# Front of a four-batch network kernel cut by batch: earlier stores of the first head stack, and the magnitude bounds of batches 2 and 3 moved into attention

## The chip, the cores and the metric

The kernel runs on one core of one Trainium2 chip. The metric is the device time of one execution in microseconds; the kernel before takes 602.78 us (median of three runs, 601.86 to 604.3). Engines are named as the profile names them: PE multiplies matrices, PEld loads its weights, DVE is the vector engine, ACT the scalar engine, POOL is GpSimd, SP issues most transfers.

## What is computed

Four layers in a row on x of 4 batches x 512 tokens x 128 channels, each added to x after a layer norm: an attention with 16 heads of width 8, a routed feed-forward network (8 experts, 2 per token), a gated recurrence, and the feed-forward network again. Only the first concerns the change:

```
qkvgr = x_norm @ W.T                       # q, k, v (128 each), 16 gates
log_G = cumsum(log_sigmoid(gates), tokens)
S = Q K^T                                  # per head
Z = 2*log(|S| + 1e-7) + log(scale) + log_G[t] - log_G[s]   (causal)
P = exp(Z - rowmax);  y = (P V) / sum(P)
```

So a weight is (|S| + 1e-7)^2 times an exponential of a difference of gate sums. The kernel squares `|S|` on ACT and multiplies by the exponential on POOL.

## The kernel before, in words

There is no scheduler: every engine's program is written out by hand, runs in order, and waits on semaphores. A wait that is not yet met holds everything behind it on that engine.

**The front (before attention).** A norm is done for 8 tiles at a time (two batches): DVE takes statistics (`norm_stats_half`), POOL raises to the power -0.5 (`norm_root_half`, L172), DVE applies (L178). Per batch, PE turns the normed tiles (L242), ACT copies them (L251), PE projects q and k (L523) and values with gates (L529), ACT copies them out (`proj_scalar`). Per half (two batches) the gates go through `gates_scalar` (Abs, Exp, Ln on ACT, L580 to L582), `gates_vector` (L596 to L618), `gates_tensor` (prefix sums L541, turning of the three bf16 parts L552) and, per batch, `gate_rows_vector` (L623, L625).

**The bound.** q is scaled by a factor from the greatest |q| and |k| of its batch. `bound_vector` (L633) takes the maxima of each row of partitions on DVE, `bound_pool` (L497) reduces them over the partitions with POOL's all-reduce, `bound_scale_vector` (L639 to L644) makes the factor in six small operations. It is done for two batches at a time, twice, both times in the front.

**The stack.** q (scaled) and k are split into three bf16 parts (`parts_vector`, nine operations) and stored to memory (L435). `stack_sync` reads them back for 8 heads at a time into QS and KS (L444, L446), and `keys_sync` reads the gate rows of each group of 4 heads (L422) beside rows of ones (L418).

**Attention.** 64 heads, hh = 0 to 63, in groups G of 4, a batch is 4 groups. A group is 5 units; U counts all units. In unit U, PE makes two banks of scores (L742) and the gate differences of one head (L765, L767); DVE takes absolute values into A (L837); ACT makes the exponential E (L893) and the square (L884); POOL multiplies the two (L933). PE later sums with `vp` (L781) and `va` (L795), which ACT takes out (L903, L901). The rings are short: the scores of unit U wait for A of unit U-2; E of head hh waits for POOL's product of head hh-4; ACT issues E and the square of a unit in order, and behind unit 22 it waits for PE's sums of group 3. The parts of batch b+1 are made in the first units of batch b, and POOL makes `vp` of batch b+1 behind six heads of batch b (L685).

## Time and profile before

| | us |
|---|---|
| three runs | 602.78, 604.3, 601.86 |
| span of the profiled execution | 602.3 |
| PE busy | 470.7 (78%) |
| ACT busy | 334.9 (56%) |
| DVE busy | 334.1 (55%) |
| POOL busy | 305.8 (51%) |

The span is from the first to the last instruction of the profiled execution; the profile gives no other time for that execution, and the median of the runs lies 0.48 us above the span. The busy shares are averages over four layers of very different work. Front and first batch of attention, which the change touches, take the first 95 us or so. A row of a timeline has start, duration, engine, line, operation, output<-input, shapes, count; in square brackets stands how long the engine stood idle before it and what ended that.

### The profile page before, as it was taken

The page shows a single profiled execution, that of the slowest core. Times are in us where ns is not written, and L with a number is a line of the kernel's source. Part 1 is how long each engine was busy: PE and PEld are TensorE (multiplying, and loading weights), DVE is VectorE, ACT ScalarE, POOL GpSimd, SP SyncE. Part 2 cuts the span into 40 slices and gives each one's busy share as a digit, 9 for nine tenths or more (in the row PEclk, how much of TensorE's full clock was granted, in tenths as well). Part 3 has the DMA queues.
Part 4 walks back from the last instruction along what each step waited for, and adds up shares of the span by engine and source line. Part 5 has one row for each costly group of instructions (what it writes and reads, how often), then busy time and mean ns, then how long its engine had stood idle before and what let it go on. Part 6 is the DMA issues. An engine that isn't in the chain of part 4 may idle for free. (4 is left out here: it accounts for less than half of the span.)

```text
span 602.3 us, 11488 instructions
## 1 busy us (share of the span) xinstructions
PE 470.7 (78%) x3813; PEld 332.8 (55%) x3813; DVE 334.1 (55%) x786; ACT 334.9 (56%) x656; POOL 305.8 (51%) x323
## 2 busy tenths in 40 slices
PE   2745998889989688789885897994789876779891
PEld 1333575556556455457564575773457664457670
DVE  4747884875885898232561276746366737032121
ACT  1553895876796766635652355465356445334350
POOL 3102573564473326837637475743565842566651
PEclk9985695977798676899998799998799988798896
DMA  5065064153165910201311311112311112241213
GB/s 143 6 142 99 7 156 83 42 120 69 23 151 174 196 74 10 56 23 43 73 65 47 95 41 40 29 35 87 110 35 32 38 30 87 59 125 42 47 37 118
DMA packets 36563, 43.52 MB, mean 72 GB/s; under 512 B 5996, under 2 KB 31492, under 8 KB 36484
## 3 DMA queue, kind: packets, MB, share of 16 engines
q1 hardware_dynamic: 30620, 30.72, 20.1%
q0 software_dynamic: 5888, 12.07, 8.1%
q8 instruction: 34, 0.56, 0.4%
q14 instruction: 21, 0.17, 0.1%
HBM read 25.91 MB, written 15.86 MB: 69 GB/s over the span
## 5 line engine op out<-in xcount | busy, mean ns | idle before, releaser
L1295 POOL DMA_INDIRECT token_out<-ysb,id_out x92 | 93.6, 1017 | 112.0 <-ACT ysb L1454 88.1
L933 POOL TENSOR_TENSOR PP<-PP,E 128x512 f32<-128x512 f32 x64 | 82.3, 1287 | 96.3 <-ACT PP L884 96.1
L1514 DVE TENSOR_TENSOR hid<-silu,ps 128x352 f32<-128x352 f32 x92 | 47.8, 520 | 147.1 <-PE ps L1376 87.9
L837 DVE TENSOR_SCALAR A<-ps 128x1024 int32<-128x1024 int32 x80 | 96.7, 1221 | 29.0 <-PE ps L742 26.5
L1287 POOL DMA_INDIRECT tiled<-scaled_rows,id_in x92 | 91.5, 995 | 26.7 <-issue 24.0
L884 ACT ACTIVATE PP<-A,feps 128x1024 f32<-128x1024 f32 x80 | 91.9, 1149 | 15.9 <-DVE A L837 15.8
L1355 ACT ACTIVATE turned<-ps 128x512 f32<-128x512 f32 (+2 forms) x104 | 56.9, 547 | 73.1 <-PE ps L1343 49.7
L1389 PE MATMUL ps<-room,turned 128*128 x552 | 82.0, 287 | 18.1 <-ACT ysb L1454 15.6
L1373 PE MATMUL ps<-room,turned 128*128 x184 | 78.7, 511 | 17.8 <-ACT silu L1447 14.0
L1389 PEld LDWEIGHTS ps<-room,turned 128*128 128x128 f32 x552 | 72.5, 200 | 21.7 <-issue 21.6
L1376 PE MATMUL ps<-room,turned 128*128 x184 | 75.6, 495 | 0.0
L742 PE MATMUL ps<-QS,KS 102*128 102x128 bf16 (+2 forms) x448 | 60.9, 283 | 10.6 <-issue 6.1
L1447 ACT ACTIVATE silu<-ps 128x352 f32<-128x352 f32 x92 | 42.5, 462 | 38.3 <-PE ps L1373 30.4
L742 PEld LDWEIGHTS ps<-QS,KS 102*128 102x128 bf16 x448 | 38.3, 114 | 29.0 <-issue 18.1
L1339 PEld LDWEIGHTS ps<-ident,hid 128*128 128x128 f32 x276 | 36.8, 147 | 31.6 <-issue 20.7
L1339 PE MATMUL ps<-ident,hid 128*128 128x128 f32 x276 | 47.7, 284 | 4.7 <-issue 2.9
L1376 PEld LDWEIGHTS ps<-room,turned 128*128 128x128 f32 x184 | 37.7, 205 | 22.5 <-issue 4.9
L1454 ACT ACTIVATE ysb<-ps 128x128 f32<-128x128 f32 x92 | 25.5, 277 | 38.6 <-remote 20.3
L893 ACT ACTIVATE E<-ps 128x512 f32<-128x512 f32 x64 | 37.8, 591 | 10.4 <-PE ps L767 10.4
L1373 PEld LDWEIGHTS ps<-room,turned 128*128 128x128 f32 x184 | 30.1, 203 | 23.4 <-issue 23.1
L781 PE MATMUL ps<-PP,vp 128*9 128x128 f32 x768 | 33.4, 330 | 2.2 <-issue 2.2
L1343 PE MATMUL ps<-ident,tiled 128*128 128x128 f32 x92 | 27.0, 294 | 10.1 <-DMA tiled<-scaled_rows,id_in 9.0
(211 smaller groups left out, 651.7 us busy)
## 6 DMA issues: line engine op xcount, KB each, us to landing
QS<-parts SPq DMA_DIRECT2D x24, 192.0 KB
KS<-parts SPq DMA_DIRECT2D x24, 192.0 KB
parts<-room SPq DMA_DIRECT2D x32, 128.0 KB, 2.4
scaled_rows<-xT SPq DMA_DIRECT2D x8, 512.0 KB
yb<-token_out SPq DMA_DIRECT2D x8, 512.0 KB, 4.0
room<-in_L_ffn_w_dram SPq DMA_DIRECT2D x2, 1408.0 KB, 9.2
tiled<-scaled_rows,id_in POOLq DMA_INDIRECT x92
token_out<-ysb,id_out POOLq DMA_INDIRECT x92
```

Source lines behind the costliest of these rows:

```text
L742: return pe.matmul(bank[:, col:col + width], KS[:, slot, h, P * j:P * j + P], QS[:, slot, h, t0:t0 + width], start=True, stop=True)
L837: v.tensor_scalar(A[:, U % 3, :].bitcast(I32), ps[:, bank:bank + 2, :].rearrange("p k t -> p (k t)").bitcast(I32), 0x7fffffff, None, ALU.b ...
L884: a.activation(PP[:, G % 2, 2 * p:2 * p + 2, :].rearrange("p k t -> p (k t)"), A[:, U % 3, :], ACT.Square, bias=feps[:, G // NG:G // NG + ...
L933: g.tensor_tensor(w, w, E[:, hh % 4, :], MUL).then_inc(s_PD, 1)
L1287: g.indirect_dma_start(rows[:, J % ROWS, :], None, xs_d[m], bass.IndirectOffsetOnAxis(ap=id_in[:, m % 2, s:s + 1], axis=0)).then_inc(s_row ...
L1295: g.indirect_dma_start(yr_d[m], bass.IndirectOffsetOnAxis(ap=id_out[:, m % 2, s:s + 1], axis=0), ysb[:, J % OUTS, :], None).then_inc(s_ret ...
L1339: ins = pe.transpose(ps[:, BK_R, P * c:P * c + P], hid[:, J % 2, P * c:P * c + P], ident[:, :])
L1355: a.activation(turned[:, n % 2, c0:c1, :].rearrange("p c l -> p (c l)"), ps[:, BK_R, P * c0:P * c1], ACT.Copy).then_inc(s_t, 1)
L1373: pe.matmul(ps[:, BK_A, 0:HID], turned[:, n % 2, 3, :], w13[:, bass.ds(e, 1), 0, :].squeeze(1), start=True, stop=True).then_inc(s_AB, 1)
L1376: pe.matmul(ps[:, BK_B + J % 2, 0:HID], turned[:, n % 2, 3, :], w13[:, bass.ds(e, 1), 1, :].squeeze(1), start=True, stop=True).then_inc(s_ ...
L1389: ins = pe.matmul(ps[:, BK_Y, 0:P], turned[0:hw, n % 2, c, :], w2s[0:hw, bass.ds(e, 1), c, :].squeeze(1), start=(c == 0), stop=(c == len(H ...
L1514: v.tensor_tensor(hid[:, J % 2, 0:HID], silu[:, J % 2, :], ps[:, BK_B + J % 2, 0:HID], MUL).then_inc(s_hid, 1)
```

## The change

It does six things, all in the front and in the first 19 units of attention.

1. The norm goes batch by batch: `norm_stats`, `norm_root`, `norm_apply` with one semaphore per batch of x; the weights' transfer is issued behind batch 0 of x.
2. k is projected ahead of q; k's three parts are made and stored before the bound is known (`first_parts_vector(1)`), q's behind it.
3. The first stack is read for 4 heads instead of 8 (`first_stack_sync`), the other 4 follow; rows of ones are written by POOL (`key_ones_pool`), not by transfers.
4. Gates are done for batch 0 alone and then for batches 1 to 3 together (`GATE_UNITS`), instead of two and two. Values are copied in two operations a batch instead of four.
5. The bound is found for each batch alone. Batches 0 and 1 stay in the front. The maxima of batches 2 and 3 are taken in units 9 to 12, their all-reduces stand behind the products of heads 11 and 12 on POOL, and their factors are made on DVE in units 17 and 18.
6. DVE clears the two sum banks in units 1 and 2 instead of ahead of unit 0; PE's first scores wait no more for the cleared banks nor for the last gate row.

The core of the diff:

```diff
+        GATE_UNITS = ((0,), (1, 2, 3))
+        def first_stack_sync():
+            sp = nc.sync
+            sp.wait_ge(s_part, 4)
+            store_sync(0, 1)
+            sp.wait_ge(s_store, 16 * 5)
+            rows_of_sync(0, 0, 1, 0, GH, s_early)
+            sp.wait_ge(s_part, PARTS)
+            store_sync(0, 0)
+            sp.wait_ge(s_store, STORES)
+            rows_of_sync(0, 0, 0, 0, GH, s_early)
+            gates_sync(0)
+            ...
-        def bound_pool(hf):
+        def bound_pool(b):
             g = nc.gpsimd
-            g.wait_ge(s_mx, 4 * (hf + 1))
-            b2 = slice(2 * hf, 2 * hf + 2)
-            g.partition_all_reduce(...)
+            g.wait_ge(s_mx, 2 * (b + 1))
+            g.partition_all_reduce(mxa[:, b, :], mx[:, b, :], P, bass.bass_isa.ReduceOp.max).then_inc(s_mxa, 1)
+            g.wait_ge(s_mxa, b + 1)
+        LATE_BOUNDS = {9: (2, 0), 10: (2, 1), 11: (3, 0), 12: (3, 1)}
+        LATE_SCALES = {17: 2, 18: 3}
+        LATE_BOUNDS_POOL = {11: 2, 12: 3}
@@ heads_vector, in unit U
+                if U in (1, 2):
+                    ...
+                    v.memset(ps[:, (BK_OFF, BK_DIA)[U - 1], :], 0.0).then_inc(s_zb, 1)
+                if U in LATE_BOUNDS:
+                    bound_vector(*LATE_BOUNDS[U])
+                if U in LATE_SCALES:
+                    bound_scale_vector(LATE_SCALES[U])
@@ heads_pool, behind the product of head hh
                     g.tensor_tensor(w, w, E[:, hh % 4, :], MUL).then_inc(s_PD, 1)
                     prepare_heads_pool(hh)
+                    if hh in LATE_BOUNDS_POOL:
+                        bound_pool(LATE_BOUNDS_POOL[hh])
@@ tensor
-            for b in range(3):
+            for b in range(2):
                 turn_first_tensor(b)
                 proj_tensor(b)
+            gate_sums_tensor(0)
+            turn_first_tensor(2)
+            gate_turn_tensor(0)
+            proj_tensor(2)
             turn_first_tensor(3)
-            gates_tensor(0)
             proj_tensor(3)
-            gates_tensor(1)
+            gate_sums_tensor(1)
+            gate_turn_tensor(1)
             heads_tensor()
```

How POOL's instructions stand around heads 10 to 13, first in the kernel before (PP<-PP,E is the product of one head, vp the decayed values of batch 1):

```order
L933 TENSOR_TENSOR PP<-PP,E 128x512 [waits s_Q,s_E]
L685 TENSOR_TENSOR vp<-va,dec 128x144
L933 TENSOR_TENSOR PP<-PP,E 128x512 [waits s_Q,s_E]
L685 TENSOR_TENSOR vp<-va,dec 128x144
L933 TENSOR_TENSOR PP<-PP,E 128x512 [waits s_Q,s_E] x11
```

The last row is heads 12 to 22 in a row. The same place in the kernel after, from head 10 on (mxa<-mx is the all-reduce):

```order
L1025 TENSOR_TENSOR PP<-PP,E 128x512 [waits s_Q,s_E]
L762 TENSOR_TENSOR vp<-va,dec 128x144
L1025 TENSOR_TENSOR PP<-PP,E 128x512 [waits s_Q,s_E]
L544 ISA
L544 ISA mxa<-mx 128x2 [waits s_mx]
L762 ISA
L762 TENSOR_TENSOR vp<-va,dec 128x144 [waits s_mxa]
L1025 TENSOR_TENSOR PP<-PP,E 128x512 [waits s_Q,s_E]
L544 ISA
L544 ISA mxa<-mx 128x2 [waits s_mx]
L1025 ISA
L1025 TENSOR_TENSOR PP<-PP,E 128x512 [waits s_Q,s_E,s_mxa]
```

Two all-reduces now stand between the products of heads 11, 12 and 13, and each has a reload row ahead of it and one behind.

On DVE, the six rows of batch 2's factor stand behind the sums of unit 17 and ahead of A of unit 18, those of batch 3 ahead of A of unit 19. The first row of each six waits for its all-reduce.

PE in the front, in the kernel before (L541 the gate sums, L552 the turning of gates, L242 the turning of a batch, L523 its projection):

```order
L242 MATMUL ps<-ident,xh 128x128 [waits s_norm,s_xT]
L242 MATMUL ps<-ident,xh 128x128 x3
L541 MATMUL ps<-lg,tri 128x128 [waits s_const,s_lg]
L541 MATMUL ps<-lg,ones 128x128
L552 MATMUL ps<-identb,E 48x128 [waits s_wTc,s_const,s_g3]
```

This is behind the projection of batch 2: batch 3 is turned, then the gates of batches 0 and 1. In the kernel after:

```order
L589 MATMUL ps<-lg,tri 128x64 [waits s_const,s_lg]
L589 MATMUL ps<-lg,ones 128x64
L223 MATMUL ps<-ident,xh 128x128 [waits s_norm,s_xT]
L223 MATMUL ps<-ident,xh 128x128 x3
L603 MATMUL ps<-identb,E 48x128 [waits s_wTc,s_const,s_g3]
L603 MATMUL ps<-identb,E 48x128 x3
L570 MATMUL ps<-xT,WT 128x512 [waits s_qk,s_xT]
```

The gate sums of batch 0 now stand ahead of the turning and the projection of batch 2, directly behind the projection of batch 1.

## Rows read from the trace of the kernel before

**Rows 1.** Windows: busy time by engine, then TensorE's granted clock and DMA share.
```profile
40.00:49.00 9.00, 1.84 (x8) 1.29 (x8) 3.44 (x15) 6.10 (x12) 0.60 (x2) 0.57 0.67 116
...
90.00:108.00 18.00, 15.84 (x171) 9.74 (x160) 9.70 (x13) 11.60 (x17) 6.55 (x6) 0.62 0.36 70
```
**Rows 2.** Timeline of the front's start, and durations of two operations' tiles.
```profile
6.43 1.64 DVE L160 BATCH_NORM_STATS2 st<-xt 128x6 f32<-128x128 f32 x8 [6.43 <-DMA xt<-in_L_attn_a_x_dram]
...
9.11 1.67 POOL L172 TENSOR_TENSOR lnr<-lnv,mhalf 128x8 f32<-128x8 f32 x1 [5.86 <-DVE lnv L165]
...
10.82 2.75 DVE L178 TENSOR_SCALAR xh<-xt,mv,lnr 128x128 f32<-128x128 f32 x8 [1.86 <-POOL lnr L172]
...
DMA to landing us min/median/max: 2.7/3.5/4.0
...
L214 POOL TENSOR_TENSOR lnr<-lnv,mhalf x12: 1012/1042/1410, 126.4 to 478.6; 128x4 f32<-128x4 f32 x12
```
**Rows 3.** Timeline of POOL in the front.
```profile
16.09 1.65 POOL L172 TENSOR_TENSOR lnr<-lnv,mhalf 128x8 f32<-128x8 f32 x1 [3.37 <-DVE lnv L165]
23.79 0.39 POOL L497 PARTITION_ALL_REDUCE mxa<-mx  x1 [6.05 <-DVE mx L633]
...
31.53 0.14 POOL L480 IOTA iom<- 128x8 f32 x1 [6.84 <-issue]
...
39.91 0.39 POOL L497 PARTITION_ALL_REDUCE mxa<-mx  x1 [7.25 <-ACT z L573]
48.70 2.43 POOL L685 TENSOR_TENSOR vp<-va,dec 128x144 f32<-128x144 f32 x6 [8.40 <-ACT dec L588]
```
**Rows 4.** Timeline: last projection, last gates and the start of attention.
```profile
26.95 3.15 PE L523 MATMUL ps<-xT,WT 128*128 128x512 f32 x4 [3.41 <-ACT xT L251]
...
36.28 1.98 PE L523 MATMUL ps<-xT,WT 128*128 128x512 f32 x4
...
43.87 0.29 DVE L596 SCALAR_TENSOR_TENSOR lg<-z,az 128x128 f32<-128x128 f32 x1 [4.10 <-ACT az L582]
...
48.38 0.68 DVE L623 CAST room<-ps 48x512 bf16<-48x512 f32 x1
...
49.11 0.62 PE L552 MATMUL ps<-identb,E 128*48 128x128 bf16 x4 [0.78 <-DVE room L623]
...
54.67 1.23 DVE L837 TENSOR_SCALAR A<-ps 128x1024 int32<-128x1024 int32 x1 [1.26 <-PE ps L742]
```
**Rows 5.** Timeline of DVE: factor, parts, maxima, and units 9 to 11 and 14.
```profile
24.20 0.17 DVE L639 TENSOR_SCALAR mxa<-mxa 128x4 f32<-128x4 f32 x1 [0.73 <-POOL mxa L497]
...
25.42 0.48 DVE L655 TENSOR_SCALAR room<-room,fs 128x512 f32<-128x512 f32 x1
...
28.86 1.29 DVE L667 TENSOR_TENSOR room<-rest,room 128x512 bf16<-128x512 f32 x2
...
37.32 2.45 DVE L633 TENSOR_REDUCE mx<-room 128x1 f32<-128x512 f32 x4
...
73.63 3.55 DVE L837 TENSOR_SCALAR A<-ps 128x1024 int32<-128x1024 int32 x3
...
81.47 1.23 DVE L837 TENSOR_SCALAR A<-ps 128x1024 int32<-128x1024 int32 x1 [1.25 <-PE ps L742]
```
**Rows 6.** Timeline of attention from head 11's product to group 3's sums.
```profile
83.11 1.27 POOL L933 TENSOR_TENSOR PP<-PP,E 128x512 f32<-128x512 f32 x1 [0.20 <-ACT PP L884]
...
89.66 1.23 DVE L837 TENSOR_SCALAR A<-ps 128x1024 int32<-128x1024 int32 x1 [1.25 <-PE ps L742]
...
92.78 1.01 PE L742 MATMUL ps<-QS,KS 102*128 102x128 bf16 x6 [2.17 <-issue]
...
94.66 1.06 PE L742 MATMUL ps<-QS,KS 102*128 102x128 bf16 x6
...
96.83 0.60 ACT L893 ACTIVATE E<-ps 128x512 f32<-128x512 f32 x1 [0.29 <-PE ps L767]
...
102.07 2.75 PE L781 MATMUL ps<-PP,vp 128*9 128x128 f32 x48
```

More of the change, by code:

```diff
@@ L116, in build @@
         s_const = sem("s_const")
-        s_x = sem("s_x")
+        s_x = [sem(f"s_x{b}") for b in range(B)]
         s_w = sem("s_w")
@@ L414, in keys_sync @@
             if G < 2:
-                sp.wait_ge(s_vzp, 3 + G)
-                for r in range(GH):
-                    gates = gate_keys(G, r)[0:3].rearrange("p (n c) -> p n c", c=P)
-                    sp.dma_start(gates, bc(onesb[0:3, :].unsqueeze(1), [3, gates.shape[1], P])).then_inc(s_keys[G], 16)
+                sp.wait_ge(s_ones, G + 1)
             else:
@@ L450, in stack_sync, with stacked @@
             keys_sync(2 * n + 1)
+        def stacked(n):
+            half, b = n % 2, n // 2
+            return 16 * (7 * (b + 1) - (0 if half else 1))
         def const_pool():
@@ L475, in const_pool @@
             triangle(negmask, ALU.is_ge, NEG, 0, [[0, TB], [1, P]], -1)
-            norm_root_half(1)
+            for b in range(1, B):
+                norm_root(0, b)
             bound_pool(0)
+            key_ones_pool(False)
             part1(trib, 1.0)
@@ L600, in gates_vector @@
-            v.tensor_copy(Gt[:, b2, 0, :], own[:, :, 0])
-            link(v.tensor_copy(Ct[:, b2, 1, :], whole[:, :, 0]))
+            v.wait_ge(s_gp, u + 1)
+            own, whole = (ps[:, 6, o:o + n].rearrange("p (b t h) -> p b t h", b=nb, t=TB) for o in (0, n))
+            v.tensor_copy(Gt[:, bs, 0, :], own[:, :, 0])
+            link(v.tensor_copy(Ct[:, bs, 1, :], whole[:, :, 0]))
             for i in range(2, TB):
-                link(v.tensor_tensor(Ct[:, b2, i, :], Ct[:, b2, i - 1, :], whole[:, :, i - 1], ADD))
@@ new lines, in gates_vector @@
+            v.tensor_tensor(Gt[:, bs, 1:TB, :], Ct[:, bs, 1:TB, :], own[:, :, 1:TB], ADD).then_inc(s_gt, 1)
+            v.wait_ge(s_gt, u + 1)
+            if u:
+                v.wait_ge(s_gTp, 1)
+            left = az[:, t].rearrange("p (b i) h -> p b i h", b=nb)
+            parts = G3[:, 0:nb]
+            link(v.tensor_copy(parts[:, :, :, 0, :], Gt[:, bs]))
+            link(v.tensor_tensor(left, Gt[:, bs], parts[:, :, :, 0, :], SUB))
+            link(v.tensor_copy(parts[:, :, :, 1, :], left))
@@ new lines, in first_parts_vector @@
+        def first_parts_vector(n):
+            v = nc.vector
+            pt = part[:, 0]
+            done = 0 if n else 4
+            if n == 0:
+                v.tensor_scalar(qk[:, 0, 0, :], qk[:, 0, 0, :], fs[:, 0:1], None, MUL).then_inc(s_part, 1)
+                done += 1
+                v.wait_ge(s_part, done)
+            v.tensor_copy(pt[:, n, 0, :], qk[:, n, 0, :]).then_inc(s_part, 1)
+            v.wait_ge(s_part, done + 1)
+            v.tensor_tensor(rest[:, n, :], qk[:, n, 0, :], pt[:, n, 0, :], SUB).then_inc(s_part, 1)
+            v.wait_ge(s_part, done + 2)
+            v.tensor_copy(pt[:, n, 1, :], rest[:, n, :]).then_inc(s_part, 1)
+            v.wait_ge(s_part, done + 3)
+            v.tensor_tensor(pt[:, n, 2, :], rest[:, n, :], pt[:, n, 1, :], SUB).then_inc(s_part, 1)
@@ L881, in square_scalar @@
             a.wait_ge(s_A, U + 1)
+            if p == 0 and G % NG == 0:
+                a.wait_ge(s_fs, G // NG + 1)
             if G >= 2 and p == 0:
@@ L1753, in _ @@
             sp.wait_ge(s_fill, 64)
-            for n in range(2 * B):
+            first_stack_sync()
+            for n in range(1, 2 * B):
                 if n == 2 * B - 1:
@@ L1785, in _ @@
             proj_scalar(0)
-            proj_scalar(1)
             gates_scalar(0)
-            proj_scalar(2)
-            proj_scalar(3)
+            values_scalar(0)
+            for b in range(1, B):
+                proj_scalar(b)
+                values_scalar(b)
             gates_scalar(1)
```

293 lines of the change are left out of this document (162 added, 131 removed).

## The prediction

> **What bounds the kernel now.** I read the stage windows first. Ahead of attention no engine is full: from 40 to 49 us PE is busy 1.84 us of 9, ACT 6.10, DVE 3.44, POOL 0.60, and PE's granted clock is 0.57 [rows 1]. So the front is a chain of waits. The timeline gives its last part: the log of the gates of batches 2 and 3 reaches DVE at 43.87, PE has turned a first batch of them for DVE to cast at 48.38, turns the next at 49.11, and the first absolute value of attention starts at 54.67 [rows 4]. The stack of heads does not wait last there: its reads are long issued. Attention is then a ring of PE, DVE, ACT and POOL, in which each engine runs in order and at most a few units ahead. It is paced by whichever stands last; at unit 20 by a transfer (PE's scores of group 4 start at 92.78 after 2.17 us of idling), from there to the end of group 3's sums by PE itself, which works without a gap at a clock of 0.62 [rows 1, 6].
>
> POOL's timeline has the thing that decides this case. At L480 a plain iota comes after 6.84 us in which POOL waited for nothing that the profile shows. Ahead of this iota stands one of the reload rows. The first all-reduce comes after 6.05 us and the second after 7.25, each with a reload ahead of it, though there a semaphore came too [rows 3].
>
> **The front, step by step.** Batch 0 of x lands 3.5 us after its issue at 0.8, so at 4.3. Statistics took 2.7 us for 8 tiles (6.43 to 9.11), so 1.3 for 4; the root of 4 columns takes 1.04; DVE meanwhile does batch 1's statistics, to some 7.8; four applications at 0.345 end at 9.2, where the four first tiles were ready at 12.2 before (10.82 + 4 x 0.345) [rows 2]. The first projection is 3.0 us earlier.
>
> That gain is mostly spent. POOL has its last root at 14.6 instead of 17.7 and, one reload later, the all-reduce of batch 0 at 20.7 instead of 23.8 [rows 3]. From there the factor takes 1.2 (24.20 to 25.42) and q's parts 2.6 (0.48, and half of the rest to 30.15) [rows 5], so DVE comes to the gates of batch 0 at 25.0. PE now has the sums of these gates ahead of turning batch 2, so it stands from the end of batch 1's projection until 25, and again until the gates can be turned at 28.2. The projection of batch 2 starts at 28.5, later than the 26.95 of before. Batch 3 follows at 33.2 to 34.9, instead of 36.28, as PE projects at its high or its half clock (1.98 or 3.15 us for the same four matmuls) [rows 4]. ACT copies and the three table loads behind it are as before, so the logs reach DVE at 41.0 to 42.7, 1.2 to 2.9 us earlier than 43.87.
>
> Behind the logs the chain is longer. Three batches are in it instead of two: half as much again in the sums (0.5) and the ten small DVE operations (0.5), so the first cast comes 5.5 us behind the log instead of 4.5. Two more rounds of turn and cast follow at 1.4 each (0.68 + 0.62 + gaps), then 1.0 for the last row, 0.9 for the differences, and batch 1's factor, 1.3 with some room to 1.8, since POOL works beside it. Sum 11.5 to 12.0 against 10.8 (43.87 to 54.67, with the cleared banks, which leave this chain). Attention's first absolute value thus comes between 2.2 us earlier and at the same time; I take 1.0. The bounds: 3.0 earlier, if all of the first shift survives, and 1.0 later, if batch 3 isn't projected earlier at all.
>
> What is taken off the transfers (early stores of k, a stack of 4 heads, ones by POOL) I cost at nothing: gate rows of batch 3 are on DVE and PE behind all of it, and PE reaches its first scores only after turning them. By my times the last piece of the early stack is issued near 35 us. POOL has three more reloads (6.84, 6.05, 6.84), 1.1 of constants and six vp (2.43) [rows 3] between the all-reduce at 20.7 and attention, and a wait for batch 3's projection in them; it ends near 48 and is hidden too. If that cover were gone, its end would have to pass 52.
>
> **Late maxima.** Four reductions at 0.61 (2.45/4) join DVE in units 9 to 12, where three absolute values stand in a row without a gap (3.55 us); DVE's first slack behind them is 1.25 us, at unit 14 [rows 5]. Of 2.4 us, 1.2 are then left on the way to unit 13 and head 11's product. The bounds are 0 and 2.4.
>
> **Late all-reduces.** Head 11's product ended at 84.4 (83.11 + 1.27) [rows 6]; now at 84.4 - 1.0 + 1.2 = 84.6. From here POOL does, with nothing to run beside it: reload 6.05, all-reduce 0.39, reload 6.84, vp 0.41 (2.43/6), head 12's product 1.27, reload 6.05, all-reduce 0.39 [rows 3, 6]. That is 21.4, to 106.0. DVE stands meanwhile: it waits in unit 17 for the first of these and in unit 18 for the second; behind that is the absolute value of unit 19. The factor takes 1.3 with its start [rows 5], the absolute value 1.23, so it ends at 108.6; before it ended at 90.9. PE's scores of unit 21 need it. They began at 94.66 and now begin at 108.6, so 14.0 us later (the 2.17 us that PE stood for the transfer are hidden in this). From there PE paces as before to the end of the sums at 104.8 [rows 6], now 118.8.
>
> The other way round the ring is hidden behind that: POOL reloads again until 112.8, multiplies head 13 by 114.1, and E of head 17 starts there instead of at 96.83, 17.3 late. But ACT had slack there, since it stood for PE's sums at 104.8. Its two units end at 116.5, before 118.8, and POOL has caught up by head 19.
>
> The reload into the all-reduce's library has no row of its own. Its upper bound is 6.05 in the row nearest (7.25 in the other), its lower one is 0. I take 6.05: the reduction started only 0.31 us behind the maxima, which doesn't exclude a shorter one. The reload back has 6.84 in a row with nothing else in it, and at most 8.40 where vp waited [rows 3].
>
> [...]
>
> Sum: 602.3 (span) + 14.0 = 616.3; the median of the runs lay 0.5 above the span, so 617.
>
> **The rivals.**
> - One-way cost. Only the reload back to ordinary operations is dear; the one into the all-reduce is short (0.5). Then the second reduction ends at 95.0, unit 19's absolute value at 97.6 and PE is 2.9 late instead of 14.0: 605.7. For it: nothing but semaphores that came near both reductions. Against: 6.84 for the same kind of row in the other direction.
> - Not slower: the reloads are taken up by POOL's own waits. POOL idles between heads (0.20 before head 11 [rows 6], longer where PE paces), and if its sequencer could load while the engine waits or computes, only the front's 1.0 remains, and the late maxima vanish in the 2.17 us for the transfer: 601.8. It decides if a reload exposes less than the four heads of slack, some 8 us for all four. Against: at L480 nothing hid it, though POOL's queue held the reload right behind two short operations. With the whole 3 us of the front it would be 599.8.
> - Heavier. Both directions at their upper bounds (7.25 twice, 8.40 once on the path to unit 19) add 4.0: 621. With a front that gains nothing or loses 1.0, up to 623.
>
> **How the numbers follow.** My forecast 0.80, the one-way cost 0.05, the hidden reloads 0.06 (0.02 of it with the front's full gain), the heavier case 0.09. A measurement of this kernel tells about 0.5% (3 us) from no change. The forecast's own range is 613 to 620 (front +-2, maxima 0 to 2.4, reloads +-1). For 8 in 10 with the unknown reload I take 610 (the reload into the reduction at 4 instead of 6.05, both of them, and a front better by 2) to 622. Slower holds the forecast, the heavier case and half of the one-way cost: 0.92; the same 0.05; faster 0.03.
>
> **What would show it.** Right: POOL idle for 6 us or more at four places between the products of heads 11 and 13; DVE standing some 18 us in all in units 17 and 18; PE's granted clock low in that stretch; scores of unit 21 near 109; the first absolute value at 53 to 54. Each of head 16 to 19's products close behind the last. Wrong: those four gaps under 2 us, or attention starting before 51 us, which would mean that the gates of batches 1 to 3 don't end the front; or the late stages shorter by as much as the stall is long, which would mean slack that I haven't seen.

## The result, and the profile after

| | before | after |
|---|---|---|
| runs side by side, us | 603.54 median (601.86 to 611.1, 4 runs) | 617.04 median (614.79 to 627.11, 4 runs) |
| ratio | | 1.0245, 95% interval 1.0184 to 1.0306 |
| span of the profiled execution | 602.3 | 613.0 |
| product of head 0 starts | 57.6 | 53.3 |
| product of head 11 starts | 83.1 | 79.1 |
| product of head 13 starts | 87.7 | 111.9 |
| product of head 20 starts | 110.3 | 122.8 |
| product of head 63 (the last) starts | 247.3 | 257.0 |
| from there to the end of the span | 355.0 | 356.0 |

The kernel after is slower by 2.45%. (Its run of 627.11 us was a disturbed one and is not in the ratio; without it the median is 615.35.) The profiled run took 614.79 us at a span of 613.0, so 1.8 us lie outside the span, and not the 0.48 of the table ahead of the prediction, which set a median beside another run's span.

The table has the whole case: attention starts four microseconds earlier, loses 28 between heads 11 and 13 (32.8 instead of 4.6), and has 12 of these back by head 20. Read first the page's totals and its slices, where the stall shows as one digit. The page of the kernel after, busy time and slices (each digit is a fortieth of the span, here 15.3 us):

```profile
PE 470.9 (77%) x3813; PEld 330.9 (54%) x3813; DVE 336.8 (55%) x800; ACT 334.4 (55%) x644; POOL 311.4 (51%) x331
...
PE   4648970898897778779888698996598876779791
...
POOL 5214621665464423937546475753664852566541
PEclk9885785877987956989999698997598999797996
```

PE's work is the same to 0.2 us. It has a 0 in the seventh slice, 92 to 107 us, and POOL has a 1 beside it: PE worked 0.25 us there, and from 96 to 104 no engine but POOL did anything (windows below). The timeline of POOL, kernel after (columns as in [rows 3]; the rows answer to those of [rows 3] and [rows 6]):

```profile
19.08 0.37 POOL L544 PARTITION_ALL_REDUCE mxa<-mx  x1 [5.52 <-issue]
...
29.47 0.23 POOL L527 IOTA iom<- 128x8 f32 x1 [7.53 <-issue]
...
36.91 0.37 POOL L544 PARTITION_ALL_REDUCE mxa<-mx  x1 [6.25 <-issue]
...
46.30 2.44 POOL L762 TENSOR_TENSOR vp<-va,dec 128x144 f32<-128x144 f32 x6 [6.85 <-issue]
...
79.12 1.28 POOL L1025 TENSOR_TENSOR PP<-PP,E 128x512 f32<-128x512 f32 x1 [0.58 <-ACT PP L977]
87.03 0.37 POOL L544 PARTITION_ALL_REDUCE mxa<-mx  x1 [6.63 <-issue]
96.29 0.42 POOL L762 TENSOR_TENSOR vp<-va,dec 128x144 f32<-128x144 f32 x1 [8.89 <-issue]
...
104.03 0.37 POOL L544 PARTITION_ALL_REDUCE mxa<-mx  x1 [6.08 <-issue]
111.88 9.62 POOL L1025 TENSOR_TENSOR PP<-PP,E 128x512 f32<-128x512 f32 x7 [7.48 <-issue]
```

Between the products of heads 11 and 13 stand four gaps, 6.63, 8.89, 6.08 and 7.48 us, 29.1 in all, and each is put down to nothing that the profile shows ("issue"). They stand where the four reload rows stand in POOL's order; that the gaps come with these rows is shown by no_reload below. In the front, where all-reduces and ordinary work also alternate, there are four more of 5.5 to 7.5. The "x7" in the last row is POOL working off the heads 13 to 19 without a break: the first of them lay ready, and ACT made E of heads 17 to 19 meanwhile.

What the others did meanwhile, from the timelines of DVE, ACT and PE in the kernel after:

```profile
87.50 0.17 DVE L699 TENSOR_SCALAR mxa<-mxa 128x2 f32<-128x2 f32 x1 [4.60 <-POOL mxa L544]
...
104.43 0.17 DVE L699 TENSOR_SCALAR mxa<-mxa 128x2 f32<-128x2 f32 x1 [14.65 <-POOL mxa L544]
```
```profile
106.76 1.03 PE L826 MATMUL ps<-QS,KS 102*128 102x128 bf16 x6 [14.75 <-DVE A L920]
...
114.53 1.50 PE L869 MATMUL ps<-PP,vp 128*9 128x128 f32 x48
```
```profile
113.23 0.60 ACT L986 ACTIVATE E<-ps 128x512 f32<-128x512 f32 x1 [3.82 <-POOL PP L1025]
```

The same wait goes round: DVE stands for the maxima (4.60 and 14.65), PE for DVE's absolute value (14.75), and ACT's E of head 17 for POOL's product of head 13 (113.23, where it was 96.83 in [rows 6]). The sums of group 3 end at 116.0 where they ended at 104.8. They took 1.50 us where they took 2.75 [rows 6]: the clock is the reason, granted at 1.00 here (114.5 to 116.0) and at 0.50 there (102.0 to 104.8). Windows of 4 us over the same stretch, first before, then after (columns as in [rows 1]):

```profile
88.00:92.00 4.00, 2.61 (x76) 1.83 (x68) 1.63 (x2) 3.92 (x7) 2.96 (x3) 1.00 0.62 129
92.00:96.00 4.00, 3.22 (x21) 1.95 (x21) 1.86 (x3) 1.78 (x3) 0.57 (x1) 0.56 0.79 145
96.00:100.00 4.00, 4.00 (x22) 2.79 (x20) 2.48 (x3) 3.29 (x6) 2.56 (x2) 0.50 0.61 107
100.00:104.00 4.00, 4.00 (x52) 2.52 (x54) 2.29 (x4) 1.54 (x2) 1.27 (x1) 0.50 0.01 3
```
```profile
96.00:104.00 8.00, 0.00 (x0) 0.00 (x0) 0.00 (x0) 0.00 (x0) 1.65 (x2) 0.50 0.00 0
104.00:112.00 8.00, 5.24 (x30) 3.65 (x31) 6.26 (x12) 2.67 (x3) 0.49 (x2) 0.51 0.00 1
112.00:120.00 8.00, 5.65 (x112) 3.76 (x109) 4.23 (x6) 6.77 (x11) 8.00 (x7) 1.00 0.01 4
```

In the kernel before PE stood for 2.17 us at unit 20 [rows 6] (the profile has it waiting for the transfer of gate rows into QS, L448) and then worked from 92 to 104 at the low level of its clock (0.52 in the mean): the old kernel has a slow stretch of its own in just this place. The stall of the new one lies over it.

### The profile page after: what moved, and what is told of

It reads as the page before. It is cut to its first block and busy times, and to the rows that moved or that the text cites. A ratio compares the mean times of both kernels' runs of the same rounds, so it can differ in the third digit from the quotient of the medians.

```text
span 613.0 us, 11507 instructions
## 1 busy us (share of the span) xinstructions
PE 470.9 (77%) x3813; PEld 330.9 (54%) x3813; DVE 336.8 (55%) x800; ACT 334.4 (55%) x644; POOL 311.4 (51%) x331
## 3 DMA queue, kind: packets, MB, share of 16 engines
q1 hardware_dynamic: 30572, 30.70, 18.9%
## 5 line engine op out<-in xcount | busy, mean ns | idle before, releaser
L1389 POOL DMA_INDIRECT token_out<-ysb,id_out x92 | 95.0, 1033 | 113.2 <-ACT ysb L1548 87.6
L1449 ACT ACTIVATE turned<-ps 128x512 f32<-128x512 f32 (+2 forms) x104 | 56.9, 547 | 76.3 <-PE ps L1437 42.7
L1483 PEld LDWEIGHTS ps<-room,turned 128*128 128x128 f32 x552 | 71.4, 197 | 19.2 <-issue 19.2
L826 PE MATMUL ps<-QS,KS 102*128 102x128 bf16 (+2 forms) x448 | 58.4, 274 | 24.2 <-DVE A L920 23.9
L826 PEld LDWEIGHTS ps<-QS,KS 102*128 102x128 bf16 x448 | 36.4, 111 | 42.8 <-DVE A L920 23.4
L1433 PEld LDWEIGHTS ps<-ident,hid 128*128 128x128 f32 x276 | 36.9, 148 | 36.4 <-issue 22.1
L869 PE MATMUL ps<-PP,vp 128*9 128x128 f32 x768 | 30.6, 314 | 1.8 <-issue 1.8
```

Of the source, the lines that this page charges most:

```text
L826: return pe.matmul(bank[:, col:col + width], KS[:, slot, h, P * j:P * j + P], QS[:, slot, h, t0:t0 + width], start=True, stop=True)
L1389: g.indirect_dma_start(yr_d[m], bass.IndirectOffsetOnAxis(ap=id_out[:, m % 2, s:s + 1], axis=0), ysb[:, J % OUTS, :], None).then_inc(s_ret ...
L1433: ins = pe.transpose(ps[:, BK_R, P * c:P * c + P], hid[:, J % 2, P * c:P * c + P], ident[:, :])
L1449: a.activation(turned[:, n % 2, c0:c1, :].rearrange("p c l -> p (c l)"), ps[:, BK_R, P * c0:P * c1], ACT.Copy).then_inc(s_t, 1)
L1483: ins = pe.matmul(ps[:, BK_Y, 0:P], turned[0:hw, n % 2, c, :], w2s[0:hw, bass.ds(e, 1), c, :].squeeze(1), start=(c == 0), stop=(c == len(H ...
```

## The experiments

Eight kernels ran, one of them on two chips (front_bounds and front_bounds_b). Each ratio is against the kernel before as it ran on the same chip at the same time; its median was 610.57 us beside front_bounds, no_reload, one_pair and late_alone, 602.6 beside late_factors and 606.53 beside the others, so a time here is not to be set against 603.54. The milestones below are starts of POOL's product of a head, in us, each from the timeline of one profiled execution.

| | head 0 | head 11 | head 13 | head 19 | head 63 | to the end |
|---|---|---|---|---|---|---|
| before | 57.6 | 83.1 | 87.7 | 107.0 | 247.3 | 355.0 |
| after | 53.3 | 79.1 | 111.9 | 119.7 | 257.0 | 356.0 |
| front_bounds | 54.5 | 80.6 | 85.2 | 99.0 | 239.2 | 360.2 |
| front_bounds_b | 55.1 | 80.8 | 85.4 | 99.2 | 239.3 | 357.4 |
| no_reload | 53.4 | 79.2 | 83.8 | 97.6 | 236.5 | 364.7 |
| one_pair | 53.4 | 80.0 | 98.2 | 107.3 | 246.4 | 359.6 |
| late_alone | 57.9 | 84.6 | 116.5 | 124.5 | 262.8 | 357.6 |
| late_factors | 56.5 | 82.5 | 113.8 | 121.8 | 260.2 | 353.2 |
| extra_pair | 53.8 | 80.5 | 85.0 | 98.8 | 243.7 | 360.8 |
| late_k_store | 55.3 | 80.8 | 85.3 | 99.1 | 246.1 | 359.5 |
| best_order | 49.3 | 71.6 | 76.2 | 90.0 | 230.2 | 355.1 |

The last column is a warning. The layers behind attention are the same in all, yet took 353 to 365 us. A span alone can't tell differences of a few microseconds; so the reading goes by the milestones, and the ratios by many runs.

### front_bounds: the late bounds back in the front

```diff
-        LATE_BOUNDS = {9: (2, 0), 10: (2, 1), 11: (3, 0), 12: (3, 1)}
-        LATE_BOUNDS_POOL = {11: 2, 12: 3}
+        LATE_BOUNDS = {}
+        LATE_BOUNDS_POOL = {}
@@ front, pool
-            bound_pool(1)
+            for b in range(1, B):
+                bound_pool(b)
@@ front, vector
+            for b in range(1, B):
+                bound_vector(b, 0)
+                bound_vector(b, 1)
```

The three all-reduces of batches 1 to 3 then stand in a row; the factors are still made in units 17 and 18.

> The kernel after with the maxima and the all-reduces of batches 2 and 3 back in the front, in a row behind the one of batch 1, so that POOL reloads its library four times less; the two factors stay in units 17 and 18. Theory (the late reloads cost the time, the rest of the change gains): attention starts as early as in the kernel after (first absolute value near 50.7 us, 3.9 ahead of the kernel before) and nothing stalls behind head 11, so the span is 602.3 - 3.9 = 598.4 and the time about 599 to 600, ratio 0.994. Rival A (the front's gain is eaten by the transfer wait at unit 20, which the stall hid): the span is within 1 us of 602.3. Rival B (something else of the change costs the 11 us): the time stays above 610.

Measured: 600.49 us median (599.04 to 602.41, 4 runs), ratio to before 0.9865, 95% interval 0.9757 to 0.9973. On the second chip, as front_bounds_b, 601.53 (12 runs), ratio 0.9944 (0.9904 to 0.9985). The second run was expected as follows.

> front_bounds again, beside best_order and with more rounds, since the runs of this kernel scatter by several us on one chip: ratio to the kernel before 0.985 to 0.995 if its gain at head 63 (8 us) is real and not the chance of one profile; within 0.5% of 1 if the gain is only the 3 us at the start of attention and is lost again.

The times were met, though attention started at 51.99 and 52.55 and not at the expected 50.7. This one part carries the whole loss: with it undone, the rest of the change makes the kernel 0.6 to 1.4% faster, both intervals below 1. The second ratio, 0.9944, lies at the edge between the two readings of its expectation, so the 8 us at head 63 may be more than a usual execution gains. The three all-reduces in a row, timeline of POOL:

```profile
37.66 1.28 POOL L545 PARTITION_ALL_REDUCE mxa<-mx  x3 [6.24 <-issue]
```

One gap of 6.24 for three, so it is the change of kind that costs and not the all-reduce.

### no_reload: the same places, without the all-reduce

```diff
+            if b >= 2:
+                g.tensor_copy(mxa[:, b, :], mx[:, b, :]).then_inc(s_mxa, 1)
+            else:
                 g.partition_all_reduce(mxa[:, b, :], mx[:, b, :], P, bass.bass_isa.ReduceOp.max).then_inc(s_mxa, 1)
```

This leaves out the maximum over the partitions for batches 2 and 3; everything else, the waits too, stands where it stood.

> The kernel after with everything in its late place, but the two late all-reduces replaced by a plain copy of the same two columns on POOL; this leaves out the maximum over the partitions for batches 2 and 3. POOL needs no reload in attention. Theory (reloads alone are the cost): like front_bounds within 1 us, 598 to 600. Rival (the late maxima and factors on DVE, and the waits for them, cost by themselves): my forecast priced the maxima at 1.2 us, so 600 to 602; if they were the cause, above 610.

Measured: 602.15 us median (598.36 to 604.37, 4 runs), ratio 0.9881 (0.9762 to 1.0). The same two places on POOL:

```profile
80.48 0.18 POOL L545 COPY mxa<-mx 128x2 f32<-128x2 f32 x1
80.74 0.43 POOL L765 TENSOR_TENSOR vp<-va,dec 128x144 f32<-128x144 f32 x1
82.30 1.27 POOL L1028 TENSOR_TENSOR PP<-PP,E 128x512 f32<-128x512 f32 x1 [1.13 <-ACT PP L980]
83.51 0.18 POOL L545 COPY mxa<-mx 128x2 f32<-128x2 f32 x1
```

No gap is left, and heads 11 to 13 take 4.6 us, as in the kernel before. So the position of the bounds is harmless; their price is the reload. It also prices the stall: head 63 comes 20.5 us earlier than in the kernel after (236.5 against 257.0), while the kernel before is only 9.7 ahead of it. Of the 10.8 between no_reload and the kernel before, 3.9 are there at head 11 (the earlier start) and 5.5 more arise between heads 11 and 19, in the old kernel's own slow stretch. Windows of no_reload:

```profile
96.00:100.00 4.00, 2.52 (x28) 1.60 (x25) 4.00 (x4) 3.56 (x5) 1.72 (x2) 1.00 0.00 0
100.00:104.00 4.00, 3.36 (x49) 2.48 (x53) 3.35 (x6) 3.43 (x5) 1.37 (x2) 1.00 0.01 4
```

Here PE's clock stays at its high level where before it was at 0.50. An attention that starts 4 us earlier (head 0 at 53.4 instead of 57.6) is 9.4 ahead at head 19. PE's wait at unit 20 is there too, but shorter: 1.43 us in no_reload and 0.76 in front_bounds against 2.17 before, and behind it the clock stays high (1.00 from there to 104 us in no_reload and to 100 in front_bounds). I read this as the stack's transfer coming in time once attention starts earlier, and the clock that doesn't fall behind a shorter wait; no run takes away that transfer alone, so it is argued and not shown.

### one_pair: both late all-reduces behind head 12

```diff
-        LATE_BOUNDS_POOL = {11: 2, 12: 3}
+        LATE_BOUNDS_POOL = {12: (2, 3)}
@@ heads_pool
-                        bound_pool(LATE_BOUNDS_POOL[hh])
+                        for late in LATE_BOUNDS_POOL[hh]:
+                            bound_pool(late)
```

> The kernel after with both late all-reduces in a row behind the product of head 12, so one reload there and one back instead of four. POOL is blocked for some 6.6 + 0.4 + 0.4 + 7.5 = 15 us between heads 12 and 13. Theory (a ring of four heads hides about 8 us of POOL, and the rest stands beside PE's slow stretch and the transfer wait at unit 20): 0 to 3 us above front_bounds. Rival (each reload costs its own length, 29 us for four made 14.6): half of the stall stays, 7 us above front_bounds.

Measured: 608.38 us median (605.02 to 611.38, 10 runs), ratio 1.0015 (0.9967 to 1.0063). POOL:

```profile
83.10 1.27 POOL L1025 TENSOR_TENSOR PP<-PP,E 128x512 f32<-128x512 f32 x1 [1.38 <-ACT PP L977]
90.35 0.86 POOL L544 PARTITION_ALL_REDUCE mxa<-mx  x2 [5.97 <-issue]
98.17 7.88 POOL L1025 TENSOR_TENSOR PP<-PP,E 128x512 f32<-128x512 f32 x6 [6.96 <-ACT PP L977]
```

Two gaps instead of four, 12.9 us instead of 29.1, and head 63 comes 7.2 behind front_bounds where I had expected 0 to 3. That was a miss, and it is the rival's number (its reason, that a reload costs its own length, does not hold: see extra_pair). My 0 to 3 came from the kernel before, in which a pair would have disappeared in the slow stretch at 92 to 105; front_bounds has little of that stretch left to hide anything. As a whole one_pair is as fast as the kernel before (ratio 1.0015): the pair uses up what the new front gains. The second pair is dearer than the first: the kernel after is 10.6 behind one_pair at head 63; I take it that no slack is left to cover it. (The "ACT" in the last row is the reload again: ACT's part had long been there, as the x6 behind it shows.)

### late_alone: the kernel before with only the late bounds

```diff
+        LATE_BOUNDS = {9: (2, 0), 10: (2, 1), 11: (3, 0), 12: (3, 1)}
+        LATE_SCALES = {17: 2, 18: 3}
+        LATE_BOUNDS_POOL = {11: 2, 12: 3}
@@ front
-            bound_pool(1)
...
-            bound_vector(1)
...
-            bound_scale_vector(1)
```

> The kernel before with one part of the change alone: maxima of batches 2 and 3 in units 9 to 12, their all-reduces behind heads 11 and 12, their factors in units 17 and 18, the front otherwise as it was. Theory: attention starts 1.8 us earlier, as the second factor leaves the chain ahead of it, and the stall costs what it costs in the kernel after (14.6 us, from head 11's product to the scores of unit 21), so about 12.5 to 13.5 us above the kernel before: 615 to 617, a little over the kernel after. Rival (the stall arises only with the new front): within 3 us of the kernel before.

Measured: 625.17 us median (621.32 to 629.52, 4 runs), ratio 1.0291 (1.0152 to 1.043). Head 63 is 15.5 behind the kernel before, more than the 12.5 to 13.5 expected. The earlier start that I had expected did not come: the logs reached DVE at 45.33 (43.87 before), and attention began at 55.00 (54.67). POOL:

```profile
92.08 0.37 POOL L502 PARTITION_ALL_REDUCE mxa<-mx  x1 [6.18 <-issue]
101.48 0.42 POOL L706 TENSOR_TENSOR vp<-va,dec 128x144 f32<-128x144 f32 x1 [9.03 <-issue]
...
109.07 0.37 POOL L502 PARTITION_ALL_REDUCE mxa<-mx  x1 [5.94 <-issue]
116.51 3.72 POOL L963 TENSOR_TENSOR PP<-PP,E 128x512 f32<-128x512 f32 x3 [7.07 <-issue]
```

The gaps are those of the kernel after to 0.5 us (28.2 against 29.1). Head 11 was already 1.5 late there; that and the 14.0 between heads 11 and 63 (178.2 against 164.2 before) are the 15.5. The kernel after has 177.9 there: with the four reloads the stretch takes 178 us with either front. Without them it takes 164.2 with the old front and 157.3 to 158.6 with the new one (no_reload, front_bounds). So the late bounds cost 14 us on the old front and 19 to 21 on the new one, and the two parts of the change do not add up: at head 63 the front alone gains 8.0 and the late bounds alone lose 15.5, which would be 7.5, and the kernel after loses 9.7. The stall takes the 5.5 us that the new front saves between heads 11 and 19.

### late_factors: DVE's wait taken away, POOL's reloads left

```diff
-        LATE_SCALES = {17: 2, 18: 3}
+        LATE_SCALES = {19: 2, 25: 3}
```

In the prediction the stall ended by DVE's wait for the factor, and the other way round the ring was hidden behind it.

> The kernel after with the two late factors made on DVE in units 19 and 25 instead of 17 and 18; maxima and late all-reduces stand where they stood. It tells which way round the ring ends the stall. In the kernel after, DVE waited 4.60 and 14.65 us for the factors, unit 19's absolute value ended at 106.7, and scores of unit 21 began at 106.76, 12.1 late. My prediction held that the other way (POOL's product of head 13 at 111.9, E of head 17 at 113.2) is hidden behind that one. If this is so in the strict sense and DVE's wait is the cost, its removal gives back most of the 12 us: span 601 to 604. My theory now: POOL's way round the ring is almost as late (head 13's product cannot start before about 111.9, and everything behind E of head 17 at 113.2 follows it), so that taking away DVE's wait gains only what PE does earlier with the scores, 1 to 3 us: head 13's product again at 111 to 112, E of head 17 at 112 to 113.5, head 63's product at 254 to 256 (257.0 after), span 610 to 612.

Measured: 617.14 us median (615.2 to 620.35, 4 runs), ratio to before 1.0264 (1.0196 to 1.0332); the kernel after has 1.0245. DVE's two waits are gone, of 19.2 us 0.6 are left:

```profile
90.57 0.17 DVE L699 TENSOR_SCALAR mxa<-mxa 128x2 f32<-128x2 f32 x1 [0.58 <-POOL mxa L544]
```

and nothing is gained, where 1 to 3 us had been expected. From head 11 to head 63 it takes 177.7 us, in the kernel after 177.9. ACT and PE of late_factors:

```profile
115.20 0.60 ACT L986 ACTIVATE E<-ps 128x512 f32<-128x512 f32 x1 [12.67 <-POOL PP L1025]
```
```profile
103.34 1.06 PE L826 MATMUL ps<-QS,KS 102*128 102x384 bf16 x6
115.85 0.60 PE L851 MATMUL ps<-QS,tiled 6*128 6x128 bf16 x4 [11.45 <-ACT E L986]
...
116.92 2.68 PE L869 MATMUL ps<-PP,vp 128*9 128x128 f32 x48
```

PE now does the scores early and then stands 11.45 us for ACT's E, which waits 12.67 for the product of head 13. Behind that wait the sums of group 3 take 2.68 us at the low clock (0.53 from 115.8 to 119.6), where in the kernel after the scores that PE had done from 106.76 on stood ahead of them and they took 1.50 at 1.00. Both ways round the ring end at nearly the same place: group 3's sums end 36.9 us behind the start of head 11's product in the kernel after (116.0 less 79.1) and 37.1 in late_factors (119.6 less 82.5). The strict reading of my prediction, that one wait held everything, is refuted.

### extra_pair and late_k_store: a reload elsewhere, and the early store of k

extra_pair is front_bounds with one all-reduce more behind head 30, for whose result nobody waits:

```diff
+                        g.partition_all_reduce(spare[:, :], mx[:, 1, :], P, bass.bass_isa.ReduceOp.max).then_inc(s_spare, 1)
+                        g.wait_ge(s_spare, 1)
```

> front_bounds with one more all-reduce behind the product of head 30, into a tile that nobody reads: one reload there and one back, and no wait of DVE on it. Theory (POOL is blocked for 14 us; the ring lets ACT go on for four heads, 8 to 10 us, and only the rest shows): heads 31 on are late, and head 63 is 3 to 6 us later than in front_bounds. Rival (a pair costs its whole length wherever it stands): 14 us later. Rival (what cost in one_pair was DVE's wait for the reduction): 0 to 1 us.

```profile
139.10 0.37 POOL L1031 PARTITION_ALL_REDUCE spare<-mx  x1 [6.68 <-ACT PP L980]
146.11 6.17 POOL L1028 TENSOR_TENSOR PP<-PP,E 128x512 f32<-128x512 f32 x5 [6.63 <-issue]
```

Measured: 606.2 us in one run. The gaps are 6.68 and 6.63, head 31 is 9.4 late (146.1 against 136.7 in front_bounds), head 36 3.1 and head 63 4.5 late. So a pair of 13.7 us costs 3 to 5 in a place with slack, and 7 behind head 12; the 3 to 6 expected were met. These are single executions, and the next kernel shows one that falls 7 us behind where nothing was changed, so the 3.1 close behind the pair is the safer figure. Why the place behind head 12 is dearer, by DVE's wait for the reduction (6.87 us in one_pair) or by the ring, no run tells.

late_k_store is front_bounds with k's parts stored together with q's:

```diff
-            sp.wait_ge(s_part, 4)
+            sp.wait_ge(s_part, PARTS)
             store_sync(0, 1)
```

> front_bounds with k's parts stored together with q's, not before the bound is found, so some 6 us later. Theory (the transfers of the first stack don't end the front): attention's first absolute value within 0.3 us of front_bounds relative to the logs of batches 1 to 3 (11.4 us behind them), no difference in the time. Rival (the early store is what starts attention earlier): the first scores of PE late by up to 6 us.

Measured: 607.42 us in one run; the store starts at 25.59 instead of 19.25. Attention's first absolute value comes at 52.72 against 52.55 in front_bounds_b, and 10.65 against 10.43 us behind the log. Heads 0 to 36 stand within 0.2 us of front_bounds_b. So the early store is worth nothing at attention's start, as the prediction costed it. From head 40 on this run falls behind, by 7 us at head 52; one execution doesn't tell why, and it stays open.

### best_order: the front's order, with the bounds in it

On top of front_bounds, ACT copies the turned batches 1 and 2 before it does the logs of batch 0, PE projects batch 2 ahead of the gate sums of batch 0, and DVE applies batch 3's norm at once and takes batch 1's maxima ahead of batch 0's gate rows (DVE's lines are left out below):

```diff
@@ scalar
-            gates_scalar(0)
-            for b in range(1, B):
-                proj_scalar(b)
-                values_scalar(b)
+            proj_scalar(1)
+            values_scalar(1)
+            turn_scalar(0, 2, 0)
+            gates_scalar(0)
+            proj_scalar(2, False)
...
@@ tensor
-            for b in range(2):
+            for b in range(3):
                 turn_first_tensor(b)
                 proj_tensor(b)
-            gate_sums_tensor(0)
-            turn_first_tensor(2)
-            gate_turn_tensor(0)
-            proj_tensor(2)
             turn_first_tensor(3)
+            gate_sums_tensor(0)
             proj_tensor(3)
+            gate_turn_tensor(0)
```

> front_bounds with a new order in the front: ACT copies the turned batches 1 and 2 ahead of the logs of batch 0, PE projects batch 2 ahead of the gate sums of batch 0 and turns those gates behind the projection of batch 3, DVE applies the norm of batch 3 ahead of batch 0's factor. Theory (the last projection and the logs behind it end the front): batch 1 is projected from 17.4 instead of 19.7, batch 3 from about 29 instead of 33.2, the logs of batches 1 to 3 reach DVE about 3.5 us earlier and attention starts 3 to 3.5 us earlier; ratio to front_bounds 0.995. Rival (POOL ends the front: its vp run to 51 us in front_bounds, behind the reload): head 0's product not before 51, so 3 us of gain there are also the limit, and with a slow reload less. Rival 2 (earlier work is given back where a transfer or the clock waits): head 63 gains under 1 us.

Measured: 590.23 us median (586.57 to 595.22, 6 runs), ratio to before 0.9778 (0.9699 to 0.9857); it beats the kernel before by 2.2%, some 13 us, and so the kernel after. Against front_bounds_b beside it attention starts 8.9 us earlier where 3 to 3.5 were expected, and head 63 comes 9.1 earlier. Which of the moved pieces brings how much no run parts. PE's projections in best_order:

```profile
16.36 1.98 PE L571 MATMUL ps<-xT,WT 128*128 128x512 f32 x4 [0.92 <-ACT xT L232]
...
20.68 1.98 PE L571 MATMUL ps<-xT,WT 128*128 128x512 f32 x4 [0.92 <-ACT xT L232]
...
25.89 1.94 PE L571 MATMUL ps<-xT,WT 128*128 128x512 f32 x4
```

Batch 3 is projected at 25.9 where the kernel after does it at 32.53, and all three in 1.94 to 1.98 us, at a granted clock of 1.00. The logs reach DVE at 33.25 (39.94 after), attention's first absolute value is at 43.62 (50.73). From there POOL ends the start: the six vp come at 46.97 behind a reload of 7.13, and head 0 can't be multiplied before 49.3.

## Why the prediction was right, point by point

Forecast 617.0 (610 to 622), measured 617.04. The cause, four reloads on POOL, was right. The sum agrees more closely than its terms do: they erred by up to 3 us in both directions, and one step had the wrong wait (point 4). The hit to 0.04 us is luck. In the order of the prediction:

1. **Attention's start.** Forecast 1.0 earlier, bounds 3.0 earlier and 1.0 later. Measured 3.9 earlier (50.73 against 54.67 in [rows 4]), outside the bounds. The rows of the kernel after:

```profile
28.21 1.98 PE L570 MATMUL ps<-xT,WT 128*128 128x512 f32 x4
...
32.53 1.98 PE L570 MATMUL ps<-xT,WT 128*128 128x512 f32 x4 [0.92 <-ACT xT L232]
```
```profile
24.98 0.22 DVE L651 SCALAR_TENSOR_TENSOR lg<-z,az 128x64 f32<-128x64 f32 x1
...
39.94 0.36 DVE L651 SCALAR_TENSOR_TENSOR lg<-z,az 128x192 f32<-128x192 f32 x1 [7.97 <-ACT az L637]
```

   DVE at the gates of batch 0 was forecast at 25.0 (24.98), the projection of batch 2 at 28.5 (28.21), that of batch 3 at 33.2 to 34.9: it came at 32.53, 0.7 ahead of the early end. Of this, 0.3 are there at batch 2's start, and from there to batch 3's it took 4.3 us and not 4.7. The logs followed at 39.94 instead of 41.0 to 42.7. And the chain from the log to the first absolute value, forecast at 11.5 to 12.0, took 10.79, as long as before: the tail behind the third cast (48.05) was 2.7 instead of 3.2 to 3.7, of which the factor took 1.0 (49.70 to 50.73) and not 1.3 to 1.8. The bound of 3.0 took the shift of the first projection as the most that could survive. That shift was 3.4 (10.52 against 13.94; the first batch of x was there at 3.7 and not at 4.3), and the clock added its own: batch 2's projection took 1.98 us at a granted clock of 1.00 where it took 3.15 [rows 4] at 0.61.

   How much the clock weighs here shows in four kernels with the same front (after, no_reload, one_pair, late_factors). In the first three the first absolute value came at 50.73, 50.87 and 50.82; in late_factors at 54.01. Its rows of PE:

```profile
18.47 1.98 PE L570 MATMUL ps<-xT,WT 128*128 128x512 f32 x4 [3.05 <-ACT xT L232]
25.35 0.69 PE L589 MATMUL ps<-lg,tri 128*128 128x64 f32 x2 [3.91 <-DVE lg L651]
...
28.99 3.78 PE L570 MATMUL ps<-xT,WT 128*128 128x512 f32 x4
```

   Batch 1's projection ran fast there (1.98, in the kernel after 3.67), so PE stood 3.91 us for the gates of batch 0 instead of 0.89, its clock was at 0.50 from 25 to 30 us (1.00 in the kernel after), and batch 2's projection took 3.78. Attention started 3.3 us later; that the faster step is the cause is my reading. Two kernels with nearly this front show that a long wait is not the whole of it: in front_bounds_b and late_k_store batch 1's projection took 3.78, PE stood only 0.29 and 0.45 us for the gates, and batch 2's projection still took 3.25 and 3.46 (the clock was at 0.50 from 22 to 25 us). Their first absolute values came at 52.55 and 52.72. best_order has no wait over 1.31 us between its projections, and all but the first (3.54) took 1.94 to 1.98.

2. **Late maxima.** Forecast 1.2, bounds 0 and 2.4. From the first absolute value to head 11's product it took 28.4 us before and after (54.67 to 83.11, 50.73 to 79.12). So the cost was 0 (front_bounds, which has no reductions there, takes 28.65): the four reductions of 0.67 fitted into DVE's slack. With the start this put head 11's product at 79.1 and not at the 83.3 of the prediction.

3. **Reloads.** Forecast 6.05, 6.84, 6.05, 6.84; measured 6.63, 8.89, 6.08, 7.48. The price from the row nearest was 0.03 and 0.6 short for the way into the all-reduce and 0.6 to 2.1 short for the way back. From the end of head 11's product to the scores of unit 21 it took 26.4 (80.40 to 106.76) instead of 24.0. The three reloads on this path came to 21.6, between the 18.9 of the forecast and the 22.9 of the heavier case. The price of the way into the all-reduce was my estimate from a row at which a semaphore came too (6.05 [rows 3]); the kernel after has four clean rows, 5.52 to 6.63 us, each put down to "issue". The four ways back to ordinary arithmetic took 6.85 to 8.89 and were paid each time.

4. **DVE's wait as the end of the stall.** Forecast: the scores of unit 21 at 108.6, 14.0 late, and POOL's own way hidden behind that. Measured 106.76, 12.1 late. This step failed: POOL's way is not hidden. PE's next gate differences need the bank that E of a head frees, and in the kernel after they wait for E of head 17 (forecast at 114.1, measured 113.23) when the scores are already done:

```profile
113.88 0.39 PE L851 MATMUL ps<-QS,tiled 6*128 6x128 bf16 x4 [1.29 <-ACT E L986]
```

   So the way over POOL, ACT's E and PE ended last, by 1.3 us, with DVE's wait in place; and late_factors, which takes DVE's wait away, gains nothing and has PE standing 11.45 us for the same E. The prediction looked at ACT's slack behind that E and left out PE, which also needs it. The number held because the two ways end 1.3 us apart, which is luck and not the mechanism as forecast.

5. **From the scores to the sums.** Forecast 10.2 us, at the pace of before, measured 9.3 (106.76 to 116.03), with sums at 1.50 instead of 2.75. Heads 16 to 19 followed without a gap, as forecast.

6. **The offset.** In the profiled execution 1.8 us lie outside the span, not 0.5. Forecast for the span 616.3, measured 613.0. The 3.3 are 2.9 and 1.2 from points 1 and 2, 0.9 of point 5 and 0.5 of what follows the sums, less the 2.4 of point 3 (the rest is rounding). The forecast of the time still hit, because the median lay 4 us over this span: 1.8 outside it, and the rest because the profiled execution was the fastest of the four.

7. **What was not seen at all** is how the loss is measured: the kernel before takes 23.9 us from head 11 to head 19 where front_bounds and no_reload take 18.4, so it loses 5.5 there, behind its own transfer (2.17 us) and at the low clock (0.52 from 92 to 104). I had hidden its 2.17 us in the stall and taken the half clock behind it as the kernel's pace. Against the same front without reloads the late bounds cost 20.5 us (no_reload); the comparison with the kernel before shows 9.7 of them, since 3.9 of earlier start, the 5.5 and 1.4 further on stand against them. This is also why the expectation of one_pair missed.

The rivals: one-way cost is refuted (6.08 to 6.63 into the all-reduce), so are hidden reloads (late_alone 1.0291, and no_reload gets the time back). Of the signs named for "right" these were seen: four gaps of 6 us or more, DVE standing 19.2 us, PE's clock at 0.50 in the stall, the scores near 109 (106.8), and heads 16 to 19 close behind each other. The first absolute value at 53 to 54 was not (50.73). One sign for "wrong" came too, attention ahead of 51 us; its reading, that the gates don't end the front, was wrong itself, since the logs came 3.9 us earlier and attention with them.

## What to carry to other kernels

Count the changes between all-reduces and ordinary arithmetic on POOL as you count transfers: every all-reduce (or row of them) among ordinary arithmetic cost 12.3 to 15.5 us of POOL here for the two ways (5.54 and 6.78 in the front of extra_pair, 6.63 and 8.89 in the kernel after), and several in a row paid it once. Move such work to where the engine that waits for POOL has that much slack, or into a gap that is already paid (here the front), and don't split it. Before a stall is priced against a kernel, look whether the stretch it covers is one that the other parts of the change would have made fast: the loss is then larger than the comparison with the old kernel shows.

## What the runs showed of the hardware

- PE's clock was low behind two of its long waits: at 0.50 behind one of 3.9 us (late_factors, 25 to 30 us) and in the whole stall (88 to 112 us in the kernel after), and work behind them took 3.78 instead of 1.98 and 2.68 instead of 1.50. With one and the same front four executions reached attention at 50.7 to 50.9 or at 54.0. The wait just ahead does not decide alone: in front_bounds_b the projection took 3.25 behind a wait of 0.29.
- The rows called reloads match the gaps one by one. The program built from the kernel after has nine of them. Eight stand around its four all-reduces, and at each of the eight POOL idled for nothing that the profile shows: 5.52, 7.53, 6.25 and 6.85 us in the front, 6.63, 8.89, 6.08 and 7.48 between the products of heads 11 and 13. The ninth stands ahead of the kernel's first mask (L504, at 1.49), where POOL idled 0.50 us. no_reload lacks the last four of the eight rows, and it lacks their gaps. extra_pair has two rows more behind head 30 than front_bounds, and gaps of 6.68 and 6.63 there.
- The two ways of a reload differ. Into the all-reduce it took 5.5 to 6.8 us in the kernel after and in the experiments, back to arithmetic 6.6 to 9.0; the dearest are the three in which vp followed a single all-reduce in attention (8.89, 9.03 and 8.62 in late_factors).
- A reload can run while POOL waits for others. In the kernel before the second all-reduce starts at 39.91 after 7.25 us of idling [rows 3], 0.14 us behind the last of the maxima it waits for (37.32 + 2.45 [rows 5]). There it hid; between heads 11 and 13 the maxima had long been there (the last of them at 76.67 in the kernel after, the all-reduces at 87.03 and 104.03).
- POOL's memsets and selects behind an all-reduce have no gap ahead of them: in the kernel after they run at once, and the gap comes only ahead of the iota (7.53).

```profile
19.51 1.80 POOL L295 MEMSET tiled<- 3x2048 bf16 x1
...
21.65 0.29 POOL L504 TENSOR_SCALAR_AFFINE_SELECT trib<-trib 128x128 bf16<-128x128 bf16 x1
```

- A small DVE operation took 1.85 us instead of 0.17 while the first of these memsets ran (both from 19.5 on), in the kernel after, and 1.85 to 1.88 in every kernel with this memset:

```profile
19.48 1.85 DVE L699 TENSOR_SCALAR mxa<-mxa 128x2 f32<-128x2 f32 x1 [0.56 <-POOL mxa L544]
```

  In the kernel before the six operations of a factor took 1.31 us from 24.20 on [rows 5] and 1.79 from 49.59 on, where POOL made the six vp (48.70 to 51.13 [rows 3]). That they are in each other's way is my reading; no run parts them.
